# Turning the score maxima in fp32 and splitting them from PSUM, with a new order of slots

**Profiler page.** How to read it: one execution, slowest core, us unless ns; L and a number is a source line. 1 busy time by engine, 2 the same in 40 slices (tenths; PEclk the granted TensorE clock), 3 DMA queues, 4 the chain that set the end, 5 groups by cost and what they waited for, 6 DMA issues and landing times. The chain is left out here.

```text
span 541.9 us, 22488 instructions
## 1 busy us (share of the span) xinstructions
PE 416.0 (77%) x8771; PEld 291.7 (54%) x8771; DVE 391.4 (72%) x1104; ACT 362.8 (67%) x809; POOL 334.2 (62%) x489
## 2 busy tenths in 40 slices
PE   2339797887888878786878878888788878698862
PEld 1226565565656556564656646656565556466541
DVE  5516566697687969786888986978687887868442
ACT  3223576586886858685878867868587768667752
POOL 7645436567576757767576774766767575713433
PEclk9999998799999979898999988989798989989995
DMA  2176745356555554636364564563635554540000
GB/s 82 30 129 107 126 84 88 68 107 110 91 111 106 91 105 87 116 71 128 89 114 101 118 114 87 109 108 74 116 85 104 95 112 82 103 88 15 14 19 21
DMA packets 49497, 48.85 MB, mean 90 GB/s; under 512 B 9840, under 2 KB 43120, under 8 KB 49392
## 3 DMA queue, kind: packets, MB, share of 16 engines
q1 hardware_dynamic: 49392, 47.41, 46.2%
HBM read 30.08 MB, written 16.78 MB: 86 GB/s over the span
## 5 line engine op out<-in xcount | busy, mean ns | idle before, releaser
L347 PE MATMUL ps_s<-qk_st 48*64 48x128 bf16 (+3 forms) x2048 | 135.0, 249 | 59.1 <-DMA qk_st<-nmax_t 43.0
L576 ACT ACTIVATE probs_x<-ps_t 128x512 f32<-128x512 f32 x256 | 149.4, 596 | 40.1 <-PE ps_t L385 38.0
L370 PE MATMUL ps_t<-qk_st 50*64 50x128 bf16 (+3 forms) x2048 | 132.0, 243 | 1.7 <-issue 1.7
L347 PEld LDWEIGHTS ps_s<-qk_st 48*64 48x64 bf16 x2048 | 74.7, 112 | 104.1 <-issue 59.6
L433 PE MATMUL ps_v<-probs_x,v_st 128*32 128x256 f32 (+2 forms) x1536 | 92.7, 347 | 19.4 <-ACT probs_x L576 13.7
L362 PE MATMUL ps_s<-mask_s,ident_b 64*64 64x256 bf16 (+1 forms) x640 | 86.3, 267 | 0.0
L385 PE MATMUL ps_t<-mask_t,ident_b 64*64 64x256 bf16 (+1 forms) x640 | 84.3, 260 | 2.2 <-issue 2.2
L787 DVE TENSOR_REDUCE nmax<-ps_s 128x2 f32<-128x512 f32 x128 | 81.4, 677 | 5.2 <-PE ps_s L362 5.2
L791 DVE TENSOR_REDUCE nmax<-ps_s 128x2 f32<-128x384 f32 x128 | 70.9, 554 | 15.2 <-PE ps_s L362 11.7
L900 POOL TENSOR_TENSOR nmv<-mv,signs 128x4 f32<-128x4 f32 x64 | 16.8, 262 | 101.8 <-DVE mv L771 101.8
L370 PEld LDWEIGHTS ps_t<-qk_st 50*64 50x64 bf16 x2048 | 71.0, 110 | 3.4 <-issue 2.0
(11 more groups left out here) (92 smaller groups left out, 951.4 us busy)
## 6 DMA issues: line engine op xcount, KB each, us to landing
qk_st<-scratch SPq DMA_DIRECT2D x64, 192.0 KB
qk_st<-scratch SPq DMA_DIRECT2D x64, 128.0 KB
scratch<-parts SPq DMA_DIRECT2D x96, 64.0 KB, 2.7
scratch<-parts SPq DMA_DIRECT2D x32, 192.0 KB, 2.8
x_in<-in_L_attn_x SPq DMA_DIRECT2D x32, 128.0 KB, 4.7
qk_st<-scratch SPq DMA_DIRECT2D x64, 64.0 KB
out<-y_out SPq DMA_DIRECT2D x32, 128.0 KB, 4.0
qk_st<-nmax_t SPq DMA_DIRECT2D x128, 4.0 KB
```

The source lines that it names most:

```text
L347: nc.tensor.matmul(bank[64 * c:64 * c + 64, col:col + w], q_st[rows, n.w, 4 * c + a, KB * b:KB * b + KB], k_st[rows, n.w, 4 * c + a, 0:w], ...
L370: nc.tensor.matmul(bank[64 * c:64 * c + 64, col:col + w], k_st[rows, n.w, 4 * c + a, KB * b:KB * b + KB], q_st[rows, n.w, 4 * c + a, KB * ...
L576: nc.scalar.activation(probs_of(n, k), ps_t[k % len(ps_t)][:, :], ACT.Exp, scale=1.0 / math.sqrt(DH)).then_inc(probs_ready, 1)
```

**Timings so far.**

| what | value |
|---|---|
| time, median of 3 runs | 540.71 us (540.65 to 542.4) |
| profiled execution: its time, its span | 543.72 us, 541.9 us |
| granted TensorE clock, mean | 0.929 |
| TensorE matmul busy | 416.0 us (77%) |
| VectorE busy | 391.4 us (72%) |
| ScalarE busy | 362.8 us (67%) |
| GpSimd busy | 334.2 us (62%) |

**Reference program.**

```python
x = L0_attn_x                                   # (32, 256, 128)
qkv = (x @ w_qkv).reshape(b, n, 3, 16, 8)       # q, k, v by head
q, k = rotate(q, cos, sin), rotate(k, cos, sin)
scores = einsum('bhqd,bhkd->bhqk', q, k) / sqrt(8)   # causal mask
attn = softmax(scores) @ v
x = layernorm(x + attn.reshape(b, n, 128) @ w_o)
xq, xs = mx_quantize(x)                         # fp6 grid, blocks of 32
wq, ws = mx_quantize(weight)
out = layernorm(x + (xq * xs) @ (wq * ws).T + bias)
```

**Change tried.** The maxima of row b + 1 are no longer split before they are turned. TensorE transposes the fp32 maxima into `ps_a`, right behind the second half of the values' product, where the values' projection stood; ScalarE copies the result from PSUM to bf16 (the high part), and VectorE subtracts that from PSUM (the low part). The order of the slots changes with it:

- TensorE: the values' projection goes behind unit 2, the turn of x behind unit 4, the turn of xd behind the first half of the values' product.
- ScalarE: the maxima's copy goes behind that of `o_raw`, the copy of x behind exponential 4, the copy of queries and keys ahead of that of xd, both before exponential 7; exponentials 8 and 9 follow each other, ahead of x1 and of the second part.
- VectorE: maxima 0 to 3 of row b + 2 are interleaved with the quantisation's steps 0 to 5.

```diff
--- before.py
+++ after.py
@@ -167,8 +167,7 @@
         q_st, k_st = qk_st[:, :, 0], qk_st[:, :, 1]
         v_st = sb("v_st", [128, R, NKB, PAIRS, 32])
         nmax = sb("nmax", [128, R, PAIRS * NKB])
-        nmax_p = sb("nmax_p", [128, 2, PAIRS * NKB], BF16)
-        nmax_t = sb("nmax_t", [64, R, 2, KB], BF16)
+        nmax_t = sb("nmax_t", [PAIRS * NKB, R, 2, 128], BF16)
         probs_a = sb("probs_a", [128, R, 2, 512])
         probs_x = sb("probs_x", [128, UNITS - 2, 512])
         o_raw = sb("o_raw", [128, 512])
@@ -221,9 +220,9 @@
             sem(n) for n in ("rot1_ready", "rot2_ready", "rot_ready", "part1_ready", "rest_ready", "part2_ready",
                              "part3_ready"))
 
-        v_made, v_ready, s_made, s_used, max_part, max_split, max_turned, max_ready = (
-            sem(n) for n in ("v_made", "v_ready", "scores_made", "scores_used", "max_part", "max_split",
-                             "max_turned", "max_ready"))
+        v_made, v_ready, s_made, s_used, max_turned, max_high, max_ready = (
+            sem(n) for n in ("v_made", "v_ready", "scores_made", "scores_used", "max_turned", "max_high_ready",
+                             "max_ready"))
 
         t_made, probs_ready, pv_made = (sem(n) for n in ("t_scores_made", "probs_ready", "pv_made"))
 
@@ -316,7 +315,7 @@
                         for c in range(2):
                             rows = slice(SROWS + part, 128, 64)
                             sp.dma_start(q_st[rows, n.w, 4 * c:4 * c + 4, :].rearrange("p a n -> p (a n)"),
-                                         nmax_t[32 * c:32 * c + 32, n.r, part, :]).then_inc(s_mrow[n.r], 16)
+                                         nmax_t[:, n.r, part, KB * c:KB * c + KB]).then_inc(s_mrow[n.r], 16)
                 n = b + 6
                 if n.here:
                     if n.after(R):
@@ -448,16 +447,11 @@
                 n = b - 1
                 if n.here:
                     pv_group(n, 1)
-                n = b + 2
-                if n.here:
-                    pe.wait_ge(x_t_ready, n.count(1, 1))
-                    bank_free((qk_ready, 1, b + 4), (x_t_ready, 1, b + 4), (max_ready, 1, b), (v_ready, 2, b + 1))
-                    for blk in range(NKB):
-                        for s in range(2):
-                            m = nc.tensor.matmul(ps_a[KB * s:KB * s + KB, KB * blk:KB * blk + KB],
-                                                 x_t[:, n.r, KB * blk:KB * blk + KB], w_v[:, s], start=True, stop=True,
-                                                 tile_position=(0, KB * s))
-                    m.then_inc(v_made, 1)
+                n = b + 1
+                if n.here:
+                    pe.wait_ge(s_used, n.count(UNITS, UNITS))
+                    bank_free((qk_ready, 1, b + 4), (x_t_ready, 1, b + 4), (v_ready, 2, b + 1), (max_ready, 1, b))
+                    nc.tensor.transpose(ps_a[0:PAIRS * NKB, 0:128], nmax[:, n.r, :], ident).then_inc(max_turned, 1)
                 units(b + 2, b, 1)
                 n = b - 1
                 if n.here:
@@ -471,24 +465,17 @@
                             m = nc.tensor.transpose(ps_o[:, to:to + 128], o_raw[:, k:k + 128], ident)
                     m.then_inc(o_turned, 1)
                 units(b + 2, b, 2)
-                n = b + 1
-                if n.here:
-                    pe.wait_ge(max_split, n.count(1, 1))
-                    bank_free((v_ready, 2, b + 2), (qk_ready, 1, b + 4), (x_t_ready, 1, b + 4), (max_ready, 1, b))
-                    for i in range(2):
-                        for c in range(2):
-                            m = nc.tensor.matmul(ps_a[32 * c:32 * c + 32, KB * i:KB * i + KB],
-                                                 nmax_p[64 * c:64 * c + 64, i, :], eye(c), start=True, stop=True,
-                                                 tile_position=(64 * c, 32 * c))
-                    m.then_inc(max_turned, 1)
+                n = b + 2
+                if n.here:
+                    pe.wait_ge(x_t_ready, n.count(1, 1))
+                    bank_free((max_ready, 1, b + 1), (qk_ready, 1, b + 4), (x_t_ready, 1, b + 4), (v_ready, 2, b + 1))
+                    for blk in range(NKB):
+                        for s in range(2):
+                            m = nc.tensor.matmul(ps_a[KB * s:KB * s + KB, KB * blk:KB * blk + KB],
+                                                 x_t[:, n.r, KB * blk:KB * blk + KB], w_v[:, s], start=True, stop=True,
+                                                 tile_position=(0, KB * s))
+                    m.then_inc(v_made, 1)
                 units(b + 2, b, 3)
-                n = b + 5
-                if n.here:
-                    arrived(pe, s_xin, n, 1)
-                    bank_free((max_ready, 1, b + 1), (v_ready, 2, b + 2), (qk_ready, 1, b + 4), (x_t_ready, 1, b + 4))
-                    for t in range(TILES):
-                        m = nc.tensor.transpose(ps_a[:, 128 * t:128 * t + 128], x_in[:, n.x, t, :], ident)
-                    m.then_inc(x_turned, 1)
                 n = b - 1
                 if n.here:
                     pe.wait_ge(attn_ready, n.count(1, 1))
@@ -497,7 +484,15 @@
                     for t in range(TILES):
                         m = nc.tensor.transpose(ps_o[:, 128 * t:128 * t + 128], attn[:, t, :], ident)
                     m.then_inc(attn_turned, 1)
-                units(b + 2, b, 4, 5)
+                units(b + 2, b, 4)
+                n = b + 5
+                if n.here:
+                    arrived(pe, s_xin, n, 1)
+                    bank_free((v_ready, 2, b + 2), (max_ready, 1, b + 1), (qk_ready, 1, b + 4), (x_t_ready, 1, b + 4))
+                    for t in range(TILES):
+                        m = nc.tensor.transpose(ps_a[:, 128 * t:128 * t + 128], x_in[:, n.x, t, :], ident)
+                    m.then_inc(x_turned, 1)
+                units(b + 2, b, 5)
                 n = b - 1
                 if n.here:
                     pe.wait_ge(attn_t_ready, n.count(1, 1))
@@ -510,12 +505,16 @@
                 n = b + 5
                 if n.here:
                     pe.wait_ge(x_t_ready, n.count(1, 1))
-                    bank_free((x_t_ready, 1, b + 5), (max_ready, 1, b + 1), (v_ready, 2, b + 2), (qk_ready, 1, b + 4))
+                    bank_free((x_t_ready, 1, b + 5), (v_ready, 2, b + 2), (max_ready, 1, b + 1), (qk_ready, 1, b + 4))
                     for o in range(2):
                         m = nc.tensor.matmul(ps_a[:, N * o:N * o + N], w_q[:, o, :], x_t[:, n.r, :], start=True,
                                              stop=True)
                     m.then_inc(qk_made, 1)
                 units(b + 2, b, 6)
+                units(b + 2, b, 7)
+                n = b
+                if n.here:
+                    pv_group(n, 0)
                 n = b - 2
                 if n.here:
                     pe.wait_ge(xd_ready, n.count(1, 1))
@@ -524,10 +523,6 @@
                     for t in range(TILES):
                         m = nc.tensor.transpose(ps_o[:, 128 * t:128 * t + 128], xd[:, t, :], ident)
                     m.then_inc(xd_turned, 1)
-                units(b + 2, b, 7)
-                n = b
-                if n.here:
-                    pv_group(n, 0)
                 units(b + 2, b, 8, 9)
                 n = b - 2
                 if n.here:
@@ -577,11 +572,6 @@
                                          scale=1.0 / math.sqrt(DH)).then_inc(probs_ready, 1)
 
             def slot(b):
-                n = b
-                if n.here:
-                    act.wait_ge(max_turned, n.count(1, 1))
-                    last_gone(act, s_mrow, n, 4)
-                    nc.scalar.activation(nmax_t[:, n.r].rearrange("p i q -> p (i q)"), ps_a[0:64, 0:128], ACT.Copy).then_inc(max_ready, 1)
                 E(b - 1, 3)
                 n = b - 2
                 if n.here:
@@ -590,6 +580,7 @@
                         act.wait_ge(y_made, n.count(1, 0))
                     nc.scalar.activation(attn_t[:, :].rearrange("c (t p) -> c t p", t=TILES),
                                          ps_o[:, 0:N].rearrange("c (p t) -> c t p", t=TILES), ACT.Copy).then_inc(attn_t_ready, 1)
+                E(b - 1, 4)
                 n = b + 4
                 if n.here:
                     act.wait_ge(x_turned, n.count(1, 1))
@@ -597,7 +588,7 @@
                         act.wait_ge(v_made, n.count(1, 1 - R))
                     nc.scalar.activation(x_t[:, n.r, :].rearrange("c (p t) -> c t p", t=TILES),
                                          ps_a[:, 0:N].rearrange("c (t p) -> c t p", t=TILES), ACT.Copy).then_inc(x_t_ready, 1)
-                E(b - 1, 4, 5)
+                E(b - 1, 5)
                 n = b + 3
                 if n.here:
                     act.wait_ge(rot_ready, n.count(1, 1))
@@ -612,13 +603,6 @@
                                                  bias=shift[:, 1, t:t + 1], scale=rstd[:, 1, t:t + 1])
                     m.then_inc(y_ready, 1)
```

(71 more changed lines are left out.)

**Forecast.** The prediction took a loop through the DMA queue to set the row period; some 12 us lost on its chain, less about 10 us from exponential 9, gave plus 2 us: 543 us, range 527 to 556.

**Effect.** The edit cost 1.9% of the run time.

The kernel after takes 552.82 us (median of 4, 550.25 to 558.79) against 541.56 us before, run beside it: a ratio of 1.0191, interval 1.0119 to 1.0262. Executions of one kernel spread by some 3% here, with the granted clock, so the ratios compare undisturbed executions of both, and a ratio and a ratio of medians can differ.

What follows compares the result with a forecast made beforehand.

Steps and rivals of the forecast that it cites:

- a loop through the DMA queue sets the period: TensorE's first scores wait for maxima rows, 43.0 us in 17 slots, on a chain begun by ScalarE's second part 14.07 us earlier.
- The delay of the second part: On ScalarE, following exponential 9 costs 0.58 us and xd's later turn 0.6 to 0.9 more, lengthening the chain some 1.4 us.
- forecast cost of 12 us: The chain's lengthening spans two slots, so 17 waiting slots pay about 0.7 us each, some 12 us.
- The credit for exponential 9: Exponential 9 right behind 8 starts the values' product's second half sooner: a third of TensorE's 17.7 and 13.7 us waits, about 10.
- the sum of plus 2 us, 543: Some 12 us lost on the chain against about 10 us won at the values' product; 0.45 chance of slower.
- Turning the maxima earlier: Removes a ScalarE copy and brings the maxima forward, but ahead of a queue not ready to issue them; given nothing.
- the maxima themselves are not late: SyncE issues the maxima rows behind the stores of key and query parts and the stack loads; no size given.
- VectorE's reorderings shift work that has slack: VectorE's other reorderings were taken to move only work with slack; no cost was put in the sum.

**Why the kernel became slower, and where the prediction held.**

**The main cause.** ScalarE's second part (the second bf16 term of queries and keys) opens a chain: GpSimd's third part, stores to scratch, stack loads, maxima rows, and then TensorE's next first scores, some 15.4 us later. The change put exponential 9 ahead of that second part, and, by turning xd behind the values' product, made the exponentials before it late. The second part came 0.95 us later behind the projection of queries and keys (5.39 to 6.34 us, medians), though its input from GpSimd was ready: it had followed that by 0.03 us, and now by 0.99. Moving this one instruction back ahead of exponential 9, with all the rest of the change in place, brought it to 5.44 us and the time from 1.019 (1.012 to 1.026) to 0.989 (0.984 to 0.994) of the kernel before, each beside its own runs of that kernel. Putting only the turn of xd back ahead of the product gave 0.997 (0.991 to 1.003). So undoing either of the two delays takes the loss away; their shares were not settled.

**That a loop through the DMA queue sets the period: right.** The prediction named the chain from the second part to the first scores. The two traces show it at 15.36 and 15.34 us; what changed is the way from those scores to the next second part, 14.08 to 14.80 us. Together they are 29.44 and 30.14 us for two slots. With the second part alone moved back they were 15.57 and 13.29 us, 28.86 together: the chain stays, and the way to the second part moves.

**The delay of the second part: right in kind, too large in size.** The prediction took 0.58 us for exponential 9 and 0.6 to 0.9 us for xd's later turn, 1.4 us in all; the traces show 0.95 us. In the kernel before, ScalarE could not have begun the second part earlier, since its input, GpSimd's remainder, ended just 0.03 us ahead of it, and that swallowed part (exponential 9 alone, put first in the kernel before, delayed it by 0.31 us). The values' product also starts earlier when the turn of xd is not ahead of it (1.71 us behind the projection for 2.13, medians). That the forecast cost of 12 us still came close to the 11.3 by which the medians differ is in part luck. The prediction counted on a chain that grows by 1.4 us, and charged half of this to each of 17 waiting slots; but each waiting slot closes a loop over two slots and pays the loop's whole lengthening, and this measured 0.70 us. A lengthening taken twice too large was halved for a wrong reason.

**The credit for exponential 9: the step that failed.** The prediction set 10 us against the loss, a third of the 31.4 us that it took TensorE to wait for exponentials in the values' product. That sum counts one wait twice: the 17.7 us of the weight loads and the 13.7 of the matmuls are the same stretches of time, as in this slot of before:

```profile
338.46 0.16 PEld L433 LDWEIGHTS ps_v<-probs_x,v_st 128*32 128x32 f32 x8 [1.40 <-ACT probs_x L576]
```

```profile
338.46 0.42 PE L433 MATMUL ps_v<-probs_x,v_st 128*32 128x256 f32 x4 [1.19 <-ACT probs_x L576]
```

And the wait lay off the loop: of the ten such waits of matmuls between 75 and 470 us, eight stand in slots that had not waited for maxima rows. It went almost entirely, to 0.2 us, and gave nothing that can be seen in the time. The slots that begin without a wait for the maxima rows did become shorter (12.73 us of TensorE's time for 13.05, medians), but a slot that ends early then waits for rows that come at the loop's pace. There are new waits too: 16.6 us of matmuls for exponential 7, which stands behind the copy of xd, and 51.3 us of weight loads for maxima (29.0 and 22.3) where two kinds took 18.8 before. They are not the loss: the kernel with the second part alone moved back has them as well (16.5 and 57.4 us) and is faster than before. Without the credit the sum of plus 2 us, 543, would have been plus 12. The measured 552.82 lies in the range of 527 to 556, near its upper end. The change was not worthless: with the second part back in its place, the rest of it made the kernel about 1% faster than before. Which part gave this was not parted.

**Turning the maxima earlier: given nothing; nothing seen on the loop contradicts it.** The chain from the second part didn't shorten at all (15.36 to 15.34 us); SyncE issues the maxima rows behind the stack loads. That "the maxima themselves are not late", as the prediction said, holds for the loop only. SyncE's queue did wait for them (us in total, times, longest), first before, then after:

```profile
SPq L318 <- ACT nmax_t L584: 29.2, 11, 8.5
```

```profile
SPq L317 <- DVE nmax_t L847: 16.4, 3, 7.8
```

Between 75 and 470 us these are seven waits of 9.9 us in all before, and one of 1.5 after. But six of the seven stood ahead of slots whose first scores then did not wait. No run changed the turning alone.

**"VectorE's reorderings shift work that has slack": wrong.** With VectorE's old order and the new split, the kernel took 563.71 to 598.91 us (median 591.78). The low part is read from PSUM, so the values' projection can't have the bank until VectorE comes to it (26.1 us of such waits in the profiled execution, for 1.6 in after).

**The clock was left out.** Behind a wait of 2.17 us for the maxima rows TensorE ran at half the clock in after, so this wait was paid more than once. The wait:

```profile
296.83 0.32 PE L346 MATMUL ps_s<-qk_st 48*64 48x128 bf16 x2 [2.17 <-DMA qk_st<-nmax_t]
```

The granted clock in four stretches of after (the third number from the right; first the wait, then the slot that follows it, then a later stretch of that slot, then a slot that didn't wait):

```profile
293.80:296.80 3.00, 0.86 (x16) 0.55 (x7) 1.80 (x6) 1.91 (x5) 1.20 (x2) 0.77 0.57 133
296.80:300.20 3.40, 3.37 (x53) 2.02 (x53) 0.90 (x4) 0.75 (x2) 3.02 (x7) 0.50 0.43 96
...
307.50:308.60 1.10, 1.10 (x34) 0.78 (x30) 1.07 (x6) 1.04 (x2) 0.07 (x1) 1.00 0.64 110
...
311.40:314.50 3.10, 3.06 (x82) 2.07 (x84) 2.98 (x11) 3.10 (x8) 1.56 (x2) 1.00 0.11 26
```

At 0.50 (1.2 GHz) the 16 wide matmuls of a half of the values' product take 1.72 us; at 1.00 (2.4 GHz) they take 0.96 us:

```profile
297.62 1.72 PE L432 MATMUL ps_v<-probs_x,v_st 128*32 128x256 f32 x16
...
307.59 0.96 PE L432 MATMUL ps_v<-probs_x,v_st 128*32 128x256 f32 x16
```

The Trainium skill, "TensorE: Matmul & The Clock Gate" (Part 1: The HAM clock gate), describes these two levels, with the lower one as the default, from which activity releases the engine; by the 0.50 and 1.00 above, this trace agrees on the levels. How much of the difference in time is the clock's and how much the wait's own was not parted: with x1 (the first layernorm's result) and the second part put back ahead of exponential 9, the mean clock rose (0.919 to 0.956) and the time fell (0.986 of before) together.

**What to carry to other kernels.**

In a pipeline of many engines, find which instruction opens the longest round trip, here a ScalarE copy that starts a DMA chain of 15 us, and keep it ahead of work that has slack. A wait that disappears is worth nothing if the slot then only waits longer for the round trip; credit it only if it lies on the loop, and count it once where both the weight load and the matmul show it. When a value is read from PSUM instead of SBUF, its reader's place in the order becomes part of the bank's cost.

**What had not been expected of the hardware.**

VectorE's multiplication for the quantisation (128x256 fp32, two inputs) fell from 944 to 508 ns on average, although only its place changed:

```profile
L741 DVE TENSOR_TENSOR qy<-x,qrs 128x256 f32<-128x256 f32 x32 | 30.2, 944 | 1.1
```

```profile
L730 DVE TENSOR_TENSOR qy<-x,qrs 128x256 f32<-128x256 f32 x32 | 16.3, 508 | 0.1
```

In before one of them ran from 309.17 for 1.22 us, beside a multiplication of GpSimd that ended at 310.11 (308.83 and 1.28); in after one ran for 0.42 us, in a stretch where GpSimd stood idle:

```profile
308.83 1.28 POOL L977 TENSOR_TENSOR rot<-qk_a,cos_t 128x512 f32<-128x512 f32 x1
```

```profile
309.17 1.22 DVE L741 TENSOR_TENSOR qy<-x,qrs 128x256 f32<-128x256 f32 x1
```

```profile
303.64 0.42 DVE L730 TENSOR_TENSOR qy<-x,qrs 128x256 f32<-128x256 f32 x1
```

The Trainium skill, "SBUF — State Buffer" (Summary: rules for kernel authors), says that of a VectorE operation with two SBUF inputs and a GpSimd operation that reads SBUF the second to issue is blocked until the first ends. This trace fits: the slow one ended at 310.39, 0.28 us behind GpSimd's, and so did all 21 that ran for over 1.2 us in before, each begun behind such a multiplication of GpSimd. No run here tried it by itself, and the 14 us of VectorE's time that it freed did not show in the kernel's.
